# Seven sequences in flight in the first half of a four-layer decoder, one entering tile, and cross-attention weights loaded in two groups

## What was changed

The first half has seven lanes in place of six, eight `tok` tiles in place of seven, and one `loaded` tile, into which a sequence enters, in place of two. Of attention 1's four weights the second and third (keys and values) become a load group "1c" behind the entering of sequence 1; the other two (queries and output) are loaded behind the shift row of attention 0 of sequence 0. The steps on the context wait for "1c" alone. The offsets of the first half's stages are a new set. The table of the second half is left as it is.

```diff
-LANES = {"a": 6, "c": 7}
+LANES = {"a": 7, "c": 7}
...
-    plan.step("tensor", "proj", ..., after=list(after) + weights_in(plan, at),
+    plan.step("tensor", "proj", ..., after=list(after) + weights_in(plan, at, role == "c"),
...
-    plan.step("tensor", "value_proj", ..., after=list(after) + weights_in(plan, at), ...
+    plan.step("tensor", "value_proj", ..., after=list(after) + weights_in(plan, at, role == "cv"), ...
...
-         "bias": ("scalar", None), 1: ("sync", ("enter", 1, "a")), "rows": ...
+         "bias": ("scalar", None), "1c": ("sync", ("enter", 1, "a")), 1: ("sync", ("shift_in", 0, 0)), "rows": ...
...
-AHEAD = {"a": {("shifts", 0): 0.1, ("shifts", 1): 2.4, ("shifts", 3): 0.8, "ends": 0.3, ("ends", 1): 1.3, "enters": -1.1,
-               "ffs": 8.0, ("maxima", 1): -0.2, ("gains", 2): 7.6, "norms": 0.6, ("norms", 3): 3.7,
-               ("norms", "l0_ff"): -0.3, "outs": -0.7, ("outs", 0): 0.2, ("outs", 1): 0.3, ("outs", 2): 0.6,
-               "projs": 0.8, ("projs", 0): -0.4, ("projs", 1): -0.2, "pvs": -1.0, ("pvs", 0): -0.1, "scores": 0.1,
-               ("scores", 2): 0.3, "turns": -0.6, ("turns", 1): 3.1, ("turns", 2): -0.1, "values": -0.4,
-               ("values", 0): 3.1},
+AHEAD = {"a": {("shifts", 0): 0.1, ("shifts", 1): 2.4, ("shifts", 2): 0.3, ("shifts", 3): 0.8, ("shifts", "l0_ff"): -1.0,
+               "ends": 0.3, ("ends", 1): 1.3, ("ends", 3): 0.3, "enters": -0.6, ("enters", 1): -0.1, ("enters", 3): -4.9,
+               "ffs": 8.0, "gains": -1.7, ("gains", 2): 7.6, "norms": 0.7, ("norms", 1): -0.7, ("norms", 3): 3.7,
+               ("norms", "l0_ff"): -0.6, "outs": -0.7, ("outs", 0): 0.2, ("outs", 1): 0.3, ("outs", 2): 7.9,
+               ("outs", 3): -0.1, "projs": 0.8, ("projs", 0): -0.4, ("projs", 1): -1.8, ("projs", 3): -0.4,
+               ("projs", "l0_ff"): -0.6, "pvs": -1.0, ("pvs", 0): 0.5, ("pvs", 2): -0.2, ("pvs", "l0_ff"): 0.5,
+               "scores": 0.1, ("scores", 2): 0.3, "turns": -0.6, ("turns", 1): 3.1, "values": -0.4, ("values", 0): 2.9,
+               ("values", 1): -0.2},
...
-def weights_in(plan, at):
-    key = ("load", -1, "a", at)
+def weights_in(plan, at, context=False):
+    key = ("load", -1, "a", "1c" if at == 1 and context else at)
...
-        for weights in weights_in(k.plan, at):
+        for weights in weights_in(k.plan, at, at in CROSS and (s.kind == "value_proj" or s.part == "c")):
...
-    pool("tok", 7 if name == "a" else 8, [P, QT, D])
-    pool("loaded", 2, [P, QT, D])
+    pool("tok", 8, [P, QT, D])
+    pool("loaded", 1 if name == "a" else 2, [P, QT, D])
...
         k.weights[at] = [c.weight(f"at{at}_{n}", a[name]) for n, name in zip("qkvo", names)]
+        if at == 1:
+            c.loads["1c"] = c.loads[1][1:3]
+            del c.loads[1][1:3]
```

More of the change, by code:

```diff
@@ L274, in parts_steps @@
     stack = ({"q": "qs", "k": "ks", "c": "ctx_ks"}[role], (b, at))
-    plan.step("tensor", "proj", b, at, role, us=0.9 if role == "c" else 1.73, source=source, after=list(after) + weights_in(plan, at),
+    plan.step("tensor", "proj", b, at, role, us=0.9 if role == "c" else 1.73, source=source, after=list(after) + weights_in(plan, at, role == "c"),
               takes=["bank", "parts", "stack"], gives=gives, xt=xt, bank=bank, parts=parts, stack=stack)
@@ L294, in value_steps @@
     bank, values = ("bank", ("vals",) + lab), ("ctx_values" if role == "cv" else "values", (b, at))
-    plan.step("tensor", "value_proj", b, at, us=1.73 * f, source=source, after=list(after) + weights_in(plan, at), takes=["bank", "values"], gives=gives,
+    plan.step("tensor", "value_proj", b, at, us=1.73 * f, source=source, after=list(after) + weights_in(plan, at, role == "cv"), takes=["bank", "values"], gives=gives,
               xt=xt, bank=bank, values=values)
@@ L412 @@
 LOADS = {"first": ("sync", ("enter", 0, "a")), "ones": ("scalar", None), "masks": ("scalar", None), 0: ("sync", ("enter", 0, "a")),
-         "bias": ("scalar", None), 1: ("sync", ("enter", 1, "a")), "rows": ("sync", ("enter", 2, "a")), "gains": ("sync", ("shift_in", 0, 1)),
+         "bias": ("scalar", None), "1c": ("sync", ("enter", 1, "a")), 1: ("sync", ("shift_in", 0, 0)), "rows": ("sync", ("enter", 2, "a")), "gains": ("sync", ("shift_in", 0, 1)),
          "l0_ff": ("scalar", ("exp", 0, 0, (0, 0))), 2: ("scalar", ("exp", 0, 1, (0, 0))), 3: ("scalar", ("exp", 0, 1, (1, 0)))}
```

## The computation

```python
# first half ("a"), for each of the 16 sequences
x = x + mha(ln(x), ln(x), causal) @ m_proj_w + m_proj_b   # attention 0
x = x + mha(ln(x), ctx) @ c_proj_w + c_proj_b             # attention 1, cross: 77 rows
x = x + relu(ln(x) @ f_w1 + f_b1) @ f_w2 + f_b2           # l0_ff, 256 -> 1024 -> 256
x = ln(x + attn(x, x, causal))                            # attention 2
x = ln(x + attn(x, ctx))                                  # attention 3, cross
combine = top 2 of 8 of softmax(x @ rw + rb)              # the router
# middle ("b"): the experts' two matmuls over 39 groups of 256 sorted rows
# second half ("c"): the experts' mix and norm, layer 2 (attentions 4 and 5, feed-forward), layer 3 (attention 6)
```

## Baseline

| | |
|---|---|
| time before, median of 3 runs | 3273.91 us (3268.17 to 3280.64) |
| the profiled execution's own time | 3263.0 us |
| its span in the profile | 3261.2 us |
| mean granted TensorE clock | 0.96 |
| TensorE matmul busy | 3031.6 us, 93% |
| VectorE busy | 1574.7 us, 48% |
| ScalarE busy | 1548.4 us, 47% |
| GpSimd busy | 871.0 us, 27% |
| instructions | 61820 |
| DMA | 319.34 MB, mean 98 GB/s |

### Profiler output for the unedited kernel

One profiled execution on the slowest core, in us unless ns is written; L12 is line 12 of the kernel. 1 busy time (PEld: TensorE's weight loads), 2 busy tenths in 40 slices (PEclk: granted clock), 3 DMA queues, 4 the chain that ended last, 5 costly groups with the idle time before them and its releaser, 6 DMA issues. The chain is left out here.

```text
span 3261.2 us, 61820 instructions
## 1 busy us (share of the span) xinstructions
PE 3031.6 (93%) x23913; PEld 2467.9 (76%) x24016; DVE 1574.7 (48%) x4057; ACT 1548.4 (47%) x3403; POOL 871.0 (27%) x991
## 2 busy tenths in 40 slices
PE   7899999999999999885999999889999999999996
PEld 5788877788887788663888888656777777777774
DVE  4544556655466656353101011166555666666552
ACT  4555555564655656352222222145556555665552
POOL 3112224232223423222000000152233343433241
PEclk8999999899999999995999999989999999999997
DMA  9635446535445743832666666374425564556231
GB/s 169 95 54 67 63 54 99 81 65 70 78 59 73 108 59 70 186 49 96 235 220 222 198 204 202 101 118 64 60 49 75 77 85 62 78 76 78 39 57 26
DMA packets 394607, 319.34 MB, mean 98 GB/s; under 512 B 151711, under 2 KB 378271, under 8 KB 394303
## 3 DMA queue, kind: packets, MB, share of 16 engines
q1 hardware_dynamic: 371062, 276.77, 47.1%
q0 software_dynamic: 8272, 23.73, 3.1%
q10 hardware_dynamic: 14981, 14.89, 1.6%
HBM read 134.33 MB, written 37.22 MB: 53 GB/s over the span
## 5 line engine op out<-in xcount | busy, mean ns | idle before, releaser
L1085 DVE TENSOR_REDUCE a_maxima<-a_bank 128x2 f32<-128x512 f32 (+3 forms) x576 | 340.1, 646 | 136.8 <-PE a_bank L706 136.2
L936 ACT ACTIVATE a_prob<-a_bank 128x512 f32<-128x512 f32 (+1 forms) x640 | 338.1, 599 | 121.3 <-PE a_bank L726 114.9
L936 ACT ACTIVATE c_prob<-c_bank 128x512 f32<-128x512 f32 (+1 forms) x512 | 263.7, 599 | 142.5 <-PE c_bank L726 140.8
L972 ACT ACTIVATE b_group_hidden<-b_bank,b_b 128x256 f32<-128x256 f32 x312 | 131.0, 471 | 421.3 <-PE b_bank L794 421.3
L1085 DVE TENSOR_REDUCE c_maxima<-c_bank 128x2 f32<-128x512 f32 (+2 forms) x448 | 266.3, 638 | 93.1 <-PE c_bank L706 91.8
L839 PE MATMUL a_bank<-a_causal_b,keep_identb 128*128 128x256 bf16 (+1 forms) x768 | 246.2, 321 | 43.0 <-DMA a_qs<-a_shift 25.5
L794 PE MATMUL b_bank<-b_group_xt,b_w 128*128 128x256 f32 x1248 | 284.0, 381 | 0.8 <-DVE b_group_xt L1126 0.8
L778 PE MATMUL b_bank<-b_w,b_group_hidden 128*128 128x256 f32 x1248 | 275.8, 379 | 0.9 <-ACT b_group_hidden L972 0.9
L778 PEld LDWEIGHTS b_bank<-b_w,b_group_hidden 128*128 128x128 f32 x1248 | 237.0, 190 | 33.5 <-ACT b_group_hidden L972 1.3
L794 PEld LDWEIGHTS b_bank<-b_group_xt,b_w 128*128 128x128 f32 x1248 | 235.5, 191 | 31.9 <-DVE b_group_xt L1126 1.2
L1131 DVE TENSOR_TENSOR b_group_y<-b_bank,b_b 128x512 f32<-128x512 f32 x39 | 27.0, 691 | 364.4 <-PE b_bank L778 364.4
(11 more groups left out here) (239 smaller groups left out, 6496.2 us busy)
## 6 DMA issues: line engine op xcount, KB each, us to landing
b_w<-in_L_xattn_e_w SPq DMA_DIRECT2D x78, 1024.0 KB, 7.1
a_qs<-a_parts_q SPq DMA_DIRECT2D x384, 128.0 KB, 4.4
c_qs<-c_parts_q SPq DMA_DIRECT2D x288, 128.0 KB, 4.3
a_ks<-a_parts_k SPq DMA_DIRECT2D x192, 128.0 KB
c_ks<-c_parts_k SPq DMA_DIRECT2D x96, 128.0 KB
b_group_x<-sorted_in SPq DMA_DIRECT2D x39, 256.0 KB, 6.6
sorted_out<-b_group_y ACTq DMA_DIRECT2D x39, 256.0 KB, 4.8
sorted_in<-a_zeros SPq DMA_DIRECT2D x8, 1024.0 KB, 10.4
```

The lines of the kernel that those rows point to most:

```text
L936: act.activation(prob[0:rows, first:first + cols], bank[0:rows, 0, 0:cols], ACT.Exp, scale=SCALE).then_inc(k.own(s), 1)
L972: ins = act.activation(hidden[:, f, :], bank[:, 0, j * S:(j + 1) * S], ACT.Gelu, bias=b1[:, f:f + 1])
L1085: v.tensor_reduce(maxima[:, q:q + qn, h:h + n].rearrange("p q h -> p h q"), bank[:, 0, 0:cols].rearrange("p (j q n) -> p j q n", j=n, q=qn ...
```

## On the chip

New time over old: 0.9878, so faster.

The changed kernel takes 3230.31 us (3227.7 to 3233.77, 4 runs) against 3271.12 us (3268.17 to 3280.64, 4 runs): ratio 0.9878, 95% interval 0.9859 to 0.9897, or 41 us less. I had forecast 3255 us. The direction and the range held; the size missed by half.

What follows compares the result with a forecast made beforehand. TensorE was taken to bound the first half; 13 us from the middle, 5 from the drain and 2 from the start sum to 20, 3274 to 3254 us. It predicted 3255 us, range 3222 to 3289.

Steps and rivals of the forecast that it cites:

- The bound and the place: First half, 0 to about 1549 us: TensorE, busy 93% of the whole span, bounds it; only its idle and lower clock winnable.
- The middle: 400 to 800 us: 26 us idle plus 14 of clock, together 40; a seventh sequence filling holes wins a third, 13 us.
- the forecast 20 us: Whole gain forecast, all in the first half: 3274 to 3254 us, about 0.6%.
- the stretch that I had priced: 400 to 800 us in the first half: 26 us idle and 14 us lost to clocks of 0.96 and 0.97.
- the longest wait, 14.4 us: Among TensorE's waits in the middle, mostly short ones for the copied shift row and parts, one of 14.4 us stands alone.
- The reason given for it: Middle of the first half: a seventh sequence can fill TensorE's short waits; unchanged pools limit this to 13 us.
- The drain: Last 81.5 us slice of the first half: sequences enter earlier and drain more closely packed, winning 5 of 53 us.
- The half-busy slice: Last 81.5 us of the first half: TensorE busy half the time at half clock, at least 33 us idle, some 20 clock.
- The start: First 60 us, 21 idle and about 8 of clock: later weight loads may help, the single entering tile hinders; net 2 us.
- The first tile's wait: Longest wait at the start, 7.6 us; may shrink because two of four cross-attention weights load later.
- The way to the other side: First half: start 5 us longer, last slice's drain 10 us longer, middle gains nothing: 3289 us; chance of slower 0.20.
- The rival that only the stacks bound the sequences: First half: stacks, not lanes, held sequences back; middle gains only a few microseconds, about 3268 us; no separate chance given.

## Looking back

### Why the prediction was right in direction and wrong in size

The main cause of the 41 us is the new order of the first half's steps, which the seventh lane, with its tiles, and the new table of offsets make only together. Neither part does it alone: the new table with six lanes took 3273.35 us (ratio 1.0003 to the kernel before), and seven lanes with the old table took 3281.03 us (1.0035); together they take 3230.31 (0.9878). What the order gives is denser work on TensorE: over the first half its idle time fell from 141.7 to 119.7 us, and the same matmuls took 9.8 us less. TensorE's waits for copied parts and shift rows fell by 14.3 us and those for VectorE by 8.8 us, with no single wait behind them. The last sequence enters at 1139.3 us in place of 1173.4. That the table gains because it fits seven sequences, and not because it is one of many good draws, is not shown.

Point by point:

- **The bound and the place: right.** I said that TensorE bounds the half and that only its idle time and lost clock can be won there. The first half ended 31.9 us sooner and the profiled span was 31.5 us shorter, so all that the two traces show (32 of the 41 us) came from there.
- **The middle, "a third of the 40 us, 13 us": the step that failed.** This term was to bring most of the forecast 20 us, and it was too small. Between 200 us and 99 us ahead of the end idle time alone fell by 20.0 us. From 400 to 800 us idle time fell from 25.8 to 14.6 us, and the clock's cost (length times what the clock lacks of 1.00) from 14 to 6 us: 19 of 40, nearer to half. The same order reached past the stretch that I had priced: idle fell by another 4.9 us from 800 to 1200 and by 7.3 us from 1200 to 99 us ahead of the end, and it rose by 3.4 us from 200 to 400 us. I had summed one stretch, one slice and the start, which held some 92 of the 141.7 us of idle time, and left out the 50 that lay between. One reading was wrong too: I took the longest wait, 14.4 us, for one in the middle, but it ends at 1384 us, 155 us ahead of the end.
- **The reason given for it: wrong.** I took the seventh sequence to fill holes by its presence, and gave the table no term, without a reason. With seven lanes and the old table TensorE idled 149.8 us in the first half, where it had idled 141.7 before. The instruction order is fixed when the kernel is built, so a ready sequence fills a hole only where the order puts its work there.
- **The drain, "5 us of the last slice's 53": missed as put.** The last 99 us are alike, 54.19 and 54.08 us busy. They hold the ends of the last three sequences, some 25 us apart in both kernels, and an 18.2 us wait for the first sorted rows. The half-busy slice did not say that anything could fill it. The closer packing came one step earlier: in the 101 us ahead of them idle time fell by 6.2 us.
- **The start, 2 us: small, as forecast.** Idle time of the first 60 us fell from 21.0 to 19.9 us, though with 239 matmuls in place of 258; over 200 us it fell by 2.2 us, with 1568 in place of 1548. The first tile's wait, which I thought might shrink, went from 7.6 to 8.0 us. The split of the loads plays no part: with one load group again the kernel took 3229.61 us. The one entering tile was not tried by itself; with six lanes and the new table, the new tiles and loads together made the kernel 37 us slower (3310.74 against 3273.35). Whether the tiles cost anything beside the seventh lane is not shown.
- **The way to the other side (a longer start, a longer drain and nothing gained in the middle, 3289 us) did not come.** Parts of the change alone were slower, 3281.03 us for seven lanes with the old table and 3310.74 for six lanes with the new table, tiles and loads, but not in that way: of the 8 us and 35 us that they idled more in the first half, the first 200 us held none and the last 99 us none and 3. What idle time they added lies between.
- **The rival that only the stacks bound the sequences (about 3268 us) fell:** the time ended 38 us below it. In the plan a sequence enters only when another has given back its lane. The entering load itself waits for its tile alone, so the lane bounds the order and not the run: before, three of the ten later loads start up to 9 us ahead of the end of the scatter that frees their lane (560.25 against 569.6 us), and the others up to 11 us behind one; after, all nine start at the end of one or up to 7 us behind it.

How much belongs to the lane and how much to the fit is only bounded. Six lanes with a newly searched table and nothing else changed took 3253.63 and 3242.74 us (0.9933 and 0.9896; before was 3275.29 on that chip), so another table alone gave 22 and 33 us, up to four fifths of the gain. Seven lanes with tables from the same search took 3212.85 and 3254.68 us (0.9818 and 0.9946). The better of seven lanes is ahead of both with six, the other is no better than either; tables of equal lanes differ by 11 to 42 us, which is as much as the whole change. That the seventh lane has a worth of its own is possible and not shown.

The planner's own schedule, the length of the first half that it computes from estimated durations when the kernel is built, foresaw the sign of this change but not its size. It had the changed kernel 12 us shorter than before (1397 against 1409), where the trace shows 32. It had each part alone longer (1415 for the new table with six lanes, 1444 for seven lanes with the old table, 1457 for six lanes with the new table, tiles and loads), and these five kernels came out in that order on the chip: 3230.31, 3271.12, 3273.35, 3281.03 and 3310.74 us. So here the plan said before any run that this lane and this table gain nothing apart. It counts no clock, and the measured first half is 106 us longer than its schedule at the least (seven lanes, searched from the old table) and 138 at the most (six lanes, new table). And an 8 us shorter schedule of seven lanes took 24 us longer on the chip (3254.68 against 3230.31). A difference of some 10 us between two schedules does not settle their order on the chip.

In most of these rows the clock falls where TensorE idles. Two stretches of the kernel before, one without idle time and one between the waves of sequences:

```profile
200.00:300.00 100.00, 100.00 (x852) 84.50 (x851) 47.42 (x119) 53.54 (x116) 23.17 (x26) 1.00 0.43 60
...
500.00:600.00 100.00, 90.64 (x809) 73.29 (x802) 65.12 (x204) 55.91 (x124) 45.89 (x52) 0.91 0.63 96
```

With 9 us of idle time in the second, the clock was 0.91, so here a hole cost more than its length; 22.0 us of idle saved came with 9.8 us of busy time saved. There is no fixed rate, though: against the kernel before, seven lanes with the table searched from the old one saved 25.1 us of idle and 29.7 of busy time, and the new table alone added 15.0 of idle and took 0.9 of busy time away. What else moved the busy time is open.

Both levels of the clock show at the end of the first half of the kernel before. In its last 50 us TensorE was busy for 19.28 us and the granted clock was 0.53, close to the lower level (0.50 in the changed kernel, the lower level itself). When the experts' matmuls follow without a pause, the clock goes to 1.00:

```profile
1539.00:1545.00 6.00, 6.00 (x19) 5.01 (x20) 0.00 (x0) 1.21 (x4) 0.00 (x0) 0.68 1.00 338
1545.00:1560.00 15.00, 15.00 (x74) 13.20 (x73) 1.38 (x2) 3.83 (x10) 1.53 (x2) 1.00 1.04 365
```

One and the same 128x256 matmul of the experts takes 379 ns in the median and 796 ns at the most, a factor of 2.1, and none that starts after the first 8 us takes over 382 ns:

```profile
L794 PE MATMUL b_bank<-b_group_xt,b_w x1248: 379/379/796, 1539.0 to 2089.7; 128*128 128x256 f32 x179
```

The Trainium skill, page "TensorE: Matmul & The Clock Gate", section "What's actually happening", says that the gate has two states, 1.2 and 2.4 GHz, and that inactivity brings the slow one. These rows agree.

### What to carry to other kernels

In a kernel whose instruction order is fixed ahead, a resource that lets more work be in flight and the priorities that order it are one change: time them together, and before crediting the resource, refit the priorities without it and time that too. Price idle and lost clock over the whole stage rather than over its worst stretches, since one new order moves all of them, and expect nothing from the drain of the last few items: in all ten kernels here TensorE was busy for 51 to 57 of its 99 us. A planner's estimate is good for throwing out bad orders (+35 and +48 us by the plan were slower on the chip); among good ones only the chip decides.

### What the runs showed that I had not expected

- More in flight can be slower: with the old table the seventh lane, with its tiles and loads, cost 8 us (3281.03 against 3272.60 on that chip); with the new table and the same tiles and loads it gained about 80 (3230.31 against 3310.74).
- Rearranging the same instructions moves this kernel from 3212.85 to 3310.74 us, 3.0%, with nothing computed differently. All ten first halves hold 12884 or 12885 matmul records, and yet TensorE is busy with them for 1367.5 us in one kernel and 1413.0 in another.
